# Weight rounding moved beside the projections, the residual sum moved to TensorE, int8 writes as rounding

## The diff under test

16 of the 32 weight pieces are rounded in the projections block: 12 between the k tiles (three of every four), 4 in the q part, before V is divided. ScalarE issues their loads and stores there. The rounding of k, q and V by adding and subtracting a large constant goes: k and q are written as int8 by the multiplication itself, V is copied to int8 and to fp16 by ScalarE. The first q tile is transposed in the projections block. In the attention one weight piece is rounded for each row tile, instead of two. The residual is added by a fifth matmul with the identity into the projection's accumulator, ScalarE copies the sum out, and the row statistics of the first 12 row tiles are taken at the end from rows that are loaded again.

```diff
+                def round_weights(m):
+                    pool.wait_ge(s_wabs, m + 1)
+                    nc.gpsimd.tensor_scalar(w_sig[:, :], w_sig[:, :], E4M3_LEAST, None, ALU.max).then_inc(s_wsig, 1)
...
+                    nc.gpsimd.tensor_tensor(w_in(m), w_in(m), w_sig[:, :], ALU.add).then_inc(s_wsum, 1)
...
+                    nc.gpsimd.tensor_tensor(w_out[:, :], w_in(m), w_sig[:, :], ALU.subtract).then_inc(s_wr, 1)
...
                 for n in range(NT):
...
+                    if piece_at(n) is not None:
+                        round_weights(piece_at(n))
+                round_weights(W_EARLY)
                 pool.wait_ge(s_qint, 1)
...
+                for m in range(W_EARLY + 1, W_PIECES_FIRST):
+                    round_weights(m)
                 pool.wait_ge(s_row, 1)
                 for n in range(NT):
                     nc.gpsimd.tensor_tensor(Vf[:, n, :], Vf[:, n, :], row[:, :], ALU.mult).then_inc(s_vdiv, 1)
...
+                def magnitudes(m):
+                    if m > 0:
+                        store_piece(m - 1)
...
+                    act.wait_ge(s_win[m % 2], 32 * (m // 2 + 1))
+                    nc.scalar.activation(w_sig[:, :], w_in(m), ACT.Abs, scale=E4M3_SHIFT).then_inc(s_wabs, 1)
...
                     nc.scalar.copy(krep[:, p, :, 0, :], kf[:, p, :, :]).then_inc(s_khi, 1)
+                    if piece_at(n) is not None and n > 0:
+                        magnitudes(piece_at(n))
...
+                for n in range(NT):
+                    act.wait_ge(s_vdiv, n + 1)
+                    nc.scalar.copy(v8[:, n % 2, :], Vf[:, n, :]).then_inc(s_v8, 1)
+                    act.wait_ge(s_v8, n + 1)
+                    nc.scalar.copy(vint[:, n, :], v8[:, n % 2, :]).then_inc(s_vint, 1)
...
-                    if n > 0:
-                        k_low(n - 1)
                     dve.wait_ge(s_krecip, n + 1)
-                    nc.vector.tensor_tensor(k, k, krecip[:, :].unsqueeze(2).broadcast_to([P, H, HD]), ALU.mult).then_inc(s_kdiv, 1)
+                    nc.vector.tensor_tensor(k8[:, p, :].rearrange("p (h d) -> p h d", h=H), k, krecip[:, :].unsqueeze(2).broadcast_to([P, H, HD]), ALU.mult).then_inc(s_kdiv, 1)
...
-                    nc.vector.tensor_scalar(flat(kf, p), flat(kf, p), ROUND, -ROUND, ALU.add, ALU.add).then_inc(s_kround, 1)
...
+                    if n > 0:
+                        k_low(n - 1)
...
-                    round_weights(2 * t)
+                    round_weights(t)
...
-                    round_weights(2 * t + 1)
...
                     if c == DC - 1:
-                        last.then_inc(s_proj, 1)
+                        pe.wait_ge(s_xb, t + 1)
+                        nc.tensor.matmul(pm[:, :], ident[:, :], xres[:, :], start=False, stop=True,
+                                         skip_group_check=True).then_inc(s_proj, 1)
...
-                    nc.vector.tensor_tensor(x1[:, :], pm[:, :], xres[:, :], ALU.add).then_inc(s_x1, 1)
...
+                for i, t in enumerate(STATS_LATE):
+                    row_stats(NT - LATE - 1 + i, t)
+                    moments(NT - LATE - 1 + i, t)
...
+                    nc.scalar.copy(x1[:, :], pm[:, :]).then_inc(s_x1, 1)
```

More of the change, by code:

```diff
@@ L74, in carry, with gating_pieces, linear_pieces, projections @@
     eng.sem_inc(passed, 1)
-def projections(nc, x2, xT_d, cT_d, A_Wq, A_bq, A_Wkv, A_bkv, keep):
-    k3T, vint, vscale, vout, q_d, qlast, stats, ident, identb, qrep = keep
+W_PIECES = 2 * NT
+W_PIECES_FIRST = NT
+WG_COLS = 2 * D * F // P // W_PIECES
+WL_COLS = F * D // P // W_PIECES
+W_COLS = WG_COLS + WL_COLS
+def gating_pieces(a):
+    return a.rearrange("a (b r) f -> (a b) (r f)", b=P // 2).rearrange("p (n c) -> n p c", c=WG_COLS)
+def linear_pieces(a):
+    return a.rearrange("(p r) f -> p (r f)", p=P).rearrange("p (n c) -> n p c", c=WL_COLS)
+def projections(nc, x2, xT_d, cT_d, A_Wq, A_bq, A_Wkv, A_bkv, A_wg, A_wl, wg_d, wl_d, keep):
+    k3T, vint, vscale, vout, q_d, qlast, stats, ident, identb, qrep, q3T = keep
     QUAD = 4
     NQ = NT // QUAD
+    W_EARLY = NT - NQ
+    def piece_at(n):
+        return n - n // QUAD if n % QUAD != QUAD - 1 else None
     ctx = ExitStack()
@@ L111, in projections, with w_in @@
         ones = sb("ones", [P, P], FP32)
+        v8 = sb("v8", [P, 2, D], I8)
+        k8 = v8
+        w_sig = sb("w_sig_first", [P, W_COLS], FP32)
+        w_out = sb("w_out_first", [P, W_COLS], BF16)
+        w_lent = qint[:, 3:NT - 1, :].rearrange("p n d -> p (n d)").bitcast(FP32)
+        wg_from, wl_from, wg_to, wl_to = gating_pieces(A_wg), linear_pieces(A_wl), gating_pieces(wg_d), linear_pieces(wl_d)
+        def w_in(m):
+            if m < W_EARLY:
+                return w_lent[:, m % 2 * W_COLS:(m % 2 + 1) * W_COLS]
+            return Wkv[:, m % 2, 0:W_COLS]
         vdiag = kf[:, 0, :, :].rearrange("p h d -> p (h d)").rearrange("p (c t) -> p c t", c=DC)
@@ L118, in projections @@
         ps_m, ps_r = pb("ps_m"), pb("ps_r")
+        q0_ps = [ps_k[b][:, :].bitcast(BF16).rearrange("p (h t) -> p h t", h=HB) for b in range(2)]
         s_wk = [sem(f"wk_in{c}") for c in range(DC)]
@@ L129, in projections @@
         s_kf, s_kmax, s_kscale, s_krecip = sem("k_biased"), sem("k_max"), sem("k_scale"), sem("k_recip")
-        s_kdiv, s_kround, s_kval = sem("k_divided"), sem("k_rounded"), sem("k_value")
+        s_kdiv, s_kval = sem("k_as_int8"), sem("k_value")
         s_khi, s_krest, s_kmid, s_klo = sem("k_hi"), sem("k_rest"), sem("k_mid"), sem("k_lo")
@@ L135, in projections @@
         s_qf, s_qmax, s_qscale, s_qrecip = sem("q_biased"), sem("q_max"), sem("q_scale"), sem("q_recip")
-        s_qdiv, s_qint, s_qout = sem("q_divided"), sem("q_rounded"), sem("q_stored")
+        s_qint, s_qout = sem("q_rounded"), sem("q_stored")
         s_ident0, s_ident, s_ones, s_bq = sem("ident_zero"), sem("ident_ready"), sem("ones_ready"), sem("bq_scaled")
@@ L143, in projections @@
         s_vdiv, s_vint, s_vsum = sem("v_divided"), sem("v_rounded"), sem("v_out_scale")
+        s_v8, s_q0T, s_q03T = sem("v_as_int8"), sem("first_q_transposed_in_psum"), sem("first_q_transposed")
+        s_win = [sem(f"w_first_loaded{i}") for i in range(2)]
+        s_wabs, s_wsig, s_wsum, s_wr, s_wout = (sem("w_first_abs"), sem("w_first_sigma"), sem("w_first_summed"),
+                                                sem("w_first_rounded"), sem("w_first_stored"))
         s_stat, s_qrep0 = sem("q_stats"), sem("first_q_repeated")
@@ L215, in _ @@
                 nc.gpsimd.memset(ones[:, :], 1.0).then_inc(s_ones, 1)
+                def round_weights(m):
+                    pool.wait_ge(s_wabs, m + 1)
+                    nc.gpsimd.tensor_scalar(w_sig[:, :], w_sig[:, :], E4M3_LEAST, None, ALU.max).then_inc(s_wsig, 1)
+                    pool.wait_ge(s_wsig, m + 1)
+                    nc.gpsimd.tensor_tensor(w_in(m), w_in(m), w_sig[:, :], ALU.add).then_inc(s_wsum, 1)
+                    pool.wait_ge(s_wsum, m + 1)
+                    wait(pool, s_wout, m * 32)
+                    nc.gpsimd.tensor_tensor(w_out[:, :], w_in(m), w_sig[:, :], ALU.subtract).then_inc(s_wr, 1)
                 for n in range(NT):
@@ L231, in _ @@
                     nc.gpsimd.tensor_tensor(Vf[:, n, :], Vf[:, n, :], row[:, :], ALU.mult).then_inc(s_vdiv, 1)
-                pool.wait_ge(s_qrep0, 1)
             @block.scalar
@@ L243, in _, with load_piece, store_piece @@
                 act.dma_start(bq[:, :], A_bq.partition_broadcast(P)).then_inc(s_bqin, 16)
+                def load_piece(m):
+                    act.dma_start(w_in(m)[:, 0:WG_COLS], wg_from[m, :, :]).then_inc(s_win[m % 2], 16)
+                    act.dma_start(w_in(m)[:, WG_COLS:W_COLS], wl_from[m, :, :]).then_inc(s_win[m % 2], 16)
+                def store_piece(m):
+                    act.wait_ge(s_wr, m + 1)
+                    act.dma_start(wg_to[m, :, :], w_out[:, 0:WG_COLS]).then_inc(s_wout, 16)
+                    act.dma_start(wl_to[m, :, :], w_out[:, WG_COLS:W_COLS]).then_inc(s_wout, 16)
+                def magnitudes(m):
+                    if m > 0:
+                        store_piece(m - 1)
+                    if m == W_EARLY:
+                        act.wait_ge(s_v_ps, NT)
+                        load_piece(m)
+                    if m + 1 < W_PIECES_FIRST and m + 1 != W_EARLY:
+                        load_piece(m + 1)
+                    act.wait_ge(s_win[m % 2], 32 * (m // 2 + 1))
+                    nc.scalar.activation(w_sig[:, :], w_in(m), ACT.Abs, scale=E4M3_SHIFT).then_inc(s_wabs, 1)
+                load_piece(0)
                 for n in range(NT):
@@ L249, in _ @@
                     nc.scalar.copy(krep[:, p, :, 0, :], kf[:, p, :, :]).then_inc(s_khi, 1)
+                    if piece_at(n) is not None and n > 0:
+                        magnitudes(piece_at(n))
                     act.wait_ge(s_krest, n + 1)
                     nc.scalar.copy(krep[:, p, :, 1, :], kf[:, p, :, :]).then_inc(s_kmid, 1)
+                    if n == 0:
```

(132 more changed lines are left out.)

## What the kernel has to compute

```python
q = (layernorm(x) @ Wq + bq);  kv = ctx @ Wkv + bkv        # 16 heads of 32
q, k = fq_sym(q * scale, axis=-1), fq_sym(k, axis=-1)
v = fq_sym(v, axis=2)
attn = fq_unsigned(softmax(q @ k.T), axis=-1)
x = x + (attn @ v) @ Wp + bp
y = layernorm(x).astype(e4m3)
x = x + (gelu(y @ e4m3(w_gating[0])) * (y @ e4m3(w_gating[1]))).astype(e4m3) @ e4m3(w_linear)
```

## Baseline

| what | us |
|---|---|
| median of 3 runs | 1144.55 (1144.43 to 1144.84) |
| the profiled execution, its time and its span | 1143.73, 1141.9 |
| VectorE busy from 500 to 720 us | 209.14 of 220 |
| ScalarE busy in the same stretch | 202.40 of 220 |
| GpSimd busy in the same stretch | 165.23 of 220 |
| DMA share in the same stretch | 0.98 |
| VectorE, GpSimd busy from 90 to 180 us | 83.24, 31.07 of 90 |

### Its profile

The page is one execution under the profiler, slowest core; times in us unless marked ns, Lnnn a source line. Parts: engine busy times, 40 slices in busy tenths (PEclk is TensorE's granted clock), DMA queues, the critical chain, the costliest instruction groups (busy, mean ns, idle before and its releaser), DMA issues. The chain is left out here.

```text
span 1141.9 us, 20428 instructions
## 1 busy us (share of the span) xinstructions
PE 914.2 (80%) x7235; PEld 406.5 (36%) x7252; DVE 978.8 (86%) x1644; ACT 845.0 (74%) x1225; POOL 593.8 (52%) x447
## 2 busy tenths in 40 slices
PE   8999896787777776878877777877777735999996
PEld 3444342233333333333333333333333322444442
DVE  4798898999999999999999999999999915676775
ACT  1111101999899999999999998998999815888886
POOL 1131170567777778678777777776777740000000
PEclk9999997657777788776787877767867866999998
DMA  8566512699999999999899899999998949001101
GB/s 266 130 158 155 129 56 86 135 168 184 172 177 193 169 189 183 180 174 186 165 196 182 172 190 178 178 181 153 203 170 170 191 90 341 28 1 37 38 30 45
DMA packets 469461, 172.00 MB, mean 151 GB/s; under 512 B 438640, under 2 KB 449392, under 8 KB 469360
## 3 DMA queue, kind: packets, MB, share of 16 engines
q1 hardware_dynamic: 460416, 145.79, 67.0%
q0 software_dynamic: 7936, 23.08, 6.4%
q10 hardware_dynamic: 1008, 1.84, 0.5%
HBM read 46.01 MB, written 15.60 MB: 54 GB/s over the span
## 5 line engine op out<-in xcount | busy, mean ns | idle before, releaser
L895 ACT ACTIVATE prob<-staged_scores,bias 128x2048 uint8<-128x2048 f32 (+1 forms) x256 | 513.0, 2004 | 24.4 <-DMA probT<-prob 12.0
L811 DVE CUSTOM_DVE_ANT_0 staged_scores<-scores_most,zero,stats 128x1536 f32<-128x1536 f32 x256 | 461.9, 1804 | 5.3 <-PE scores_most L718 5.2
L718 PE MATMUL scores_most<-k3T,q3T 96*128 96x512 bf16 x768 | 287.1, 496 | 1.2 <-ACT q3T L860 1.2
L634 POOL CAST probT<-wordsT 128x2048 uint16<-128x2048 uint8 x128 | 240.5, 1896 | 54.0 <-DMA wordsT<-prob 51.2
L718 PE MATMUL scores_last<-k3T,q3T 96*128 96x512 bf16 x256 | 126.9, 496 | 145.4 <-DVE floor L811 144.7
L811 DVE CUSTOM_DVE_ANT_0 staged_scores<-scores_last,zero,least 128x512 f32<-128x512 f32 x256 | 207.2, 809 | 36.8 <-PE scores_last L718 3.1
L673 PE MATMUL misc<-probT,vint 128*32 128x128 f16 x4096 | 109.9, 271 | 33.6 <-POOL probT L634 26.7
L718 PEld LDWEIGHTS scores_most<-k3T,q3T 96*128 96x128 bf16 x768 | 90.5, 118 | 106.9 <-issue 76.0
L615 POOL TENSOR_SCALAR w_sig<-w_sig 128x768 f32<-128x768 f32 x32 | 67.9, 2123 | 115.8 <-ACT w_sig L866 115.8
L673 PEld LDWEIGHTS misc<-probT,vint 128*32 128x32 f16 x4096 | 82.0, 120 | 112.6 <-issue 90.0
L718 PEld LDWEIGHTS scores_last<-k3T,q3T 96*128 96x128 bf16 x256 | 25.6, 100 | 225.3 <-DVE floor L811 216.8
(11 more groups left out here) (109 smaller groups left out, 1260.6 us busy)
## 6 DMA issues: line engine op xcount, KB each, us to landing
w_in<-in_L_ffn_w_gating_dram POOLq DMA_DIRECT2D x32, 256.0 KB, 3.0
x_in<-in_x_dram SPq DMA_DIRECT2D x16, 256.0 KB, 2.7
cols<-in_x_columns_dram SPq DMA_DIRECT2D x4, 1024.0 KB, 5.8
xres<-in_x_dram SPq DMA_DIRECT2D x16, 256.0 KB, 3.3
w_in<-in_L_ffn_w_linear_dram POOLq DMA_DIRECT2D x32, 128.0 KB, 2.9
wg_scratch<-w_out POOLq DMA_DIRECT2D x32, 128.0 KB, 2.3
x_scratch<-x POOLq DMA_DIRECT2D x16, 256.0 KB, 3.2
x1c<-x_scratch SPq DMA_DIRECT2D x4, 1024.0 KB, 10.7
```

The lines of the kernel that those rows point to most:

```text
L634: nc.gpsimd.tensor_copy(halves_out[:, G % GROUPS_KEPT, j, :, :, :], word_bytes[:, i % 2, :, :, :]).then_inc(s_split, 1)
L718: nc.tensor.matmul(out, q3T[0:PARTS * HD, h, :], k3T[0:PARTS * HD, h, u * BANK:(u + 1) * BANK], start=True, stop=True).then_inc(s_scores, 1)
L811: return nc.vector.tensor_tensor_reduce(staged[:, T % STAGES, u * BANK:(u + n) * BANK], scores, zero[:, :].broadcast_to([P, n * BANK]), st ...
L895: nc.scalar.activation(out, src, ACT.Exp, bias=bias[:, T % 2:T % 2 + 1], scale=-1.0, accum_out=sums[:, t % 2, h:h + 1]).then_inc(s_exp, 1)
```

## Timing with the edit

New time over old: 1.0112, so slower.

The changed kernel takes 1158.39 us (median of 4 runs, 1155.34 to 1160.01), the kernel before 1144.69 us: a ratio of 1.0112, 95% interval 1.0097 to 1.0128. It is slower by 13.7 us.

A forecast was written before the change was run, and what follows sets the result against it. VectorE was taken to set the pace in the attention, with GpSimd holding it up in the projections. The terms -16 -2 -2 +1 +16 gave about -3 us, so 1141 us, with a range of 1127 to 1156.

The forecast's parts named there:

- q part: q part of the projections: removed rounding of q and V and four more weight pieces cancel, perhaps 2 us gained.
- k part: k part of the projections: twelve weight pieces between the k tiles, less removed rounding and TensorE waits, cost 15 to 20 us.
- 35 us of hold-up: Projections, between k tiles: VectorE loses some 50% of 70 us of GpSimd passes, 35 us.
- 6.8 us of removed rounding: k part: rounding that the change removes from VectorE, 6.8 us set against the loss to GpSimd's passes.
- 9 us of waiting for TensorE: k part: of VectorE's 22.9 us of waits for TensorE, about 9 us behind the start set against the loss.
- 11 us of removed rounding: q part: removed rounding of q and V, about 11 us, taken to cancel against four more weight pieces.
- Attention loop: Attention: VectorE loses the residual sum for 14 row tiles and statistics for 12, 0.6 us each, about 16 us gained.
- End of the attention: After the attention loop: 12 late statistics fit mostly into the wait for the last output projection, 1 us allowed.
- Start of the attention: Start of the attention: transposing the first q tile earlier gives back about 2 us.
- The prediction's own way to a slower end: k part: GpSimd passes hold three multiplications per tile, delaying the bf16 split; grows 26 us or more, time about 1151 us.

## Review

### Why the prediction of a small gain was wrong

The main cause: the 16 weight pieces that moved beside the projections are GpSimd passes of about 2 us, and VectorE's instructions with two SBUF inputs, and its small ones for the scales, are held up while such a pass runs. The k and V part grew by 21.9 us and the q part by 6.5. With the passes cut to one column, and everything else of the change kept (so the rounding of half the weights left out), the kernel took 1131.6 us instead of 1158.4, and the k part ended at 131.0 us instead of 151.6; with the passes alone, without their loads, stores and ScalarE work, it ended at 153.0 us. With all pieces back in the attention the kernel took 1138.5 us, 0.5% less than before the change.

The prediction summed five terms to -3 us; the profile gives +16. The step that failed most is the q part, by 8.5 us and with the wrong sign; the k part was put too low by 5.9 us, and the other terms were off by 4.9 us together.

- **k part: +16 predicted, +21.9 measured.** The prediction took 35 us of hold-up and credited 6.8 us of removed rounding and 9 us of waiting for TensorE (behind the first tile the trace of before has 13.2 us of it, up to 128 us). The credits were nearly right, 15.8 us against 13.4 measured: the idle time before the bias sum, nearly all of it waiting for TensorE, fell from 29.3 us without early pieces to 15.9, and this already holds the removed rounding, since TensorE sets the pace of this part when VectorE is not held: without early pieces it takes 129.7 us, as before the change. The hold-up was put too high: from the kernel without early pieces to the changed one, the three instructions with two SBUF inputs and the k scale on 128x16 grew from 34.9 to 57.2 us, so 22.3 us for 69 us of passes. The step that failed is what stands behind the hold-up and was put at nothing in the forecast: 7.3 us of waiting for the bf16 split and 2.6 us more for x rows. With these the terms make 18.8 us; the other 3 us, around the last tile, were not itemised. That +16 came as near as it did is partly luck: one term too high, others left out.
- **q part: -2 predicted, +6.5 measured.** The prediction let 11 us of removed rounding cancel against four more pieces. The step that failed is the credit: the rounding was worth 2.2 us, since the time it freed went mostly into waiting for TensorE: without early pieces the part takes 57.6 instead of 59.8 us, and VectorE waits 9.6 us for TensorE there, 2.2 before. The passes alone cost 6.5 us; with loads, stores and magnitudes it is 8.7. Four pieces stand ahead of the division of V, which begins at 187.9 instead of 144.6 us, so VectorE is held up to 210.0 us, 7.9 us from the end of the part. Between the same two kernels the q multiplications grew from 14.0 to 17.1 us, the scale instructions on 128x16 from 6.9 to 11.9 and two on 128x4 from 0.3 to 3.5: most of the hold-up here falls on small instructions with one input.
- **Attention loop: -16 predicted, -13.7 measured.** Nearly right, but partly by luck, and not for the reason given alone. The prediction took VectorE as the only limit. With the residual sum and the statistics off VectorE and all 32 pieces in the attention, the loop gains only 3.7 us, and the exponentials wait 33.4 us for transposes between 250 and 900 us; with half the pieces gone they wait 8.8 us and the loop is 10.0 us shorter. The statistics, moved back into the loop alone, cost it 3.0 us, where the prediction counted 7. So the weight move earned 10 us in the loop and paid 30.6 us for it in the projections (21.9 and 8.7 us).
- **End of the attention: +1 predicted, +3.6 measured.** The late statistics were to fit into the wait for the last projection. The overlap failed: they begin only at 946.1 us, after their rows are loaded again and about when that projection ends, and run to 959.5 us. Taken inside the loop instead, the end is 3.4 us shorter and the loop 3.0 us longer.
- **Start of the attention: -2 predicted, -2.0 measured.** The first q tile's transposes are indeed off the path.

The prediction's own way to a slower end was passes that hold VectorE for most of their length, with a k part longer by 26 us or more and a time of 1151 us. The order of events is the one that the rows show, the delayed bf16 split included, but not the size: VectorE was held for 22.3 of 69 us of passes and the k part grew by 21.9 us. The time came out above 1151 us mostly because the q part, which that way left at a gain of 2 us, lost 6.5.

Why the wait for transposes grows with the number of pieces was not isolated: fewer transfers, less GpSimd work and one ScalarE pass of 0.83 us less for each row tile (13 us in all) come together in these runs, and ScalarE is busy 607 of the 650 us from 250 to 900 us of the changed kernel, VectorE 612. Which of them earned the 10 us stays open.

### What to carry to other kernels

An engine that looks idle is not free if its instructions hold up the engine that is nearly full: before moving elementwise work to GpSimd, count in that stretch the VectorE instructions with two SBUF inputs and the small ones for scales. In this k part 69 us of passes cost VectorE 22.3 us, and the part 21.9. Work taken off VectorE counts only down to the next limit in that stage; here TensorE in the projections ended the gain early, and in the attention something beside VectorE, with waits for the transposes. Two parts of a change can depend on each other, so price each of them with the other undone.

### What the runs showed that was not expected

Even a small instruction of VectorE with one input is held for the rest of a GpSimd pass. One on 128x16 elements takes 0.17 us alone and 1.23 us during the division of V. Two on 128x4 elements, 0.17 and 0.14 us in the kernel before, take 1.72 and 1.75 us during the four pieces, and end 0.03 us after the pass beside them. The changed kernel, GpSimd and then VectorE:

```profile
165.55 1.80 POOL L263 TENSOR_TENSOR Wkv<-Wkv,w_sig_first 128x768 f32<-128x768 f32 x1
167.43 1.80 POOL L266 TENSOR_TENSOR w_out_first<-Wkv,w_sig_first 128x768 bf16<-128x768 f32 x1
```

```profile
165.66 1.72 DVE L518 TENSOR_SCALAR vscale<-vm 128x4 f32<-128x4 f32 x1
...
167.51 1.75 DVE L521 TENSOR_SCALAR vout<-vscale 128x4 f32<-128x4 f32 x1
```

The delay also reached TensorE's clock. TensorE had no matmul from 143.0 to 152.4 us of the changed kernel, while VectorE was late with the last k tile; from 152.4 to 157.0 us it was granted a mean of 0.64, between its two levels, and the first eight q matmuls of that stretch took 5.32 us, where eight took 3.70 us later. It waited another 5.05 us for VectorE's V scales before 170.1 us, the granted clock had a mean of 0.69 from 170 to 180 us, again between the levels, and VectorE in turn waited 5.32 us for the product after it. In the kernel before the clock was 0.98 in the q part.
